# Attention: where VectorE sums the local products, in front of the products of selected keys or between them

## The diff under test

In VectorE's step the local sum moves from ahead of the layer norm's end and of both products to the place between the first and the second product. Units of 2 tiles have no second product, so there the sum stands behind the only one. No instruction is added or removed, and no wait is changed.

```diff
                     if gi and k == 5:
                         softmax_weights(before)
-                    if 2 <= k <= BLK + 2:
-                        local_sum(gi, gi % GROUPS, k - 2)
                     if gi % GROUPS == GROUPS - 1:
...
                             norm_end(it)
                     if three:
                         selected_products(*three, 0)
+                    if 2 <= k <= BLK + 2:
+                        local_sum(gi, gi % GROUPS, k - 2)
                     if three:
                         selected_products(*three, 1)
```

## The computation

```python
kc = kb.mean(3)                                   # block means
sc = einsum('bhsd,bhnd->bhsn', q, kc) * scale
top_idx = top_k(where(not_own, softmax(sc), -1.0), NSEL - 1)[1]
idx = concatenate([own_idx, top_idx], axis=-1)
sk, sv = kb[idx], vb[idx]                         # 2 blocks of 4 keys, values
sf = einsum('bhsd,bhskd->bhsk', q, sk) * scale
of = einsum('bhsk,bhskd->bhsd', softmax(sf), sv)
sw = einsum('bhsd,bhsjd->bhsj', q, kw) * scale    # this token and the one before
o = g0 * oc + g1 * of + g2 * ow
```

## Where the time went without the edit

| | |
|---|---|
| time, median of 3 (lowest to highest) | 1112.83 us (1112.27 to 1112.91) |
| the profiled execution's own time | 1113.27 us |
| its span, slowest core (all cores) | 1111.5 us (1105.4 to 1111.5) |
| TensorE matmul busy | 995.4 us, 90% |
| VectorE busy | 794.5 us, 71% |
| ScalarE busy | 786.5 us, 71% |
| GpSimd busy | 649.1 us, 58% |

### Its profile

One profiled execution on the slowest core, in us unless ns is written; L12 is line 12 of the kernel. 1 busy time (PEld: TensorE's weight loads), 2 busy tenths in 40 slices (PEclk: granted clock), 3 DMA queues, 4 the chain that ended last, 5 costly groups with the idle time before them and its releaser, 6 DMA issues. The chain is left out here.

```text
span 1111.5 us, 22554 instructions; the slowest of 8 cores (1105.4 to 1111.5 us)
## 1 busy us (share of the span) xinstructions
PE 995.4 (90%) x7452; PEld 869.0 (78%) x7548; DVE 794.5 (71%) x1576; ACT 786.5 (71%) x2522; POOL 649.1 (58%) x801
## 2 busy tenths in 40 slices
PE   4499999999999999899998899999999999519998
PEld 3288889989898988788988889898989888515443
DVE  4444877787778678767786578777877777787754
ACT  3359787878887887587966788788778967314553
POOL 2242585968587768565957568767776867521000
PEclk9779999999999999899998999999999999759999
DMA  3132133204220432022200432132112320000000
GB/s 89 29 84 65 34 87 76 60 10 98 56 52 14 94 73 55 4 56 68 67 22 3 99 80 56 28 79 64 45 40 67 72 82 1 10 19 1 6 5 10
DMA packets 39490, 54.52 MB, mean 49 GB/s; under 512 B 11280, under 2 KB 29136, under 8 KB 39248
## 3 DMA queue, kind: packets, MB, share of 16 engines
q1 hardware_dynamic: 39216, 52.78, 19.9%
q10 hardware_dynamic: 160, 0.30, 0.1%
HBM read 5.85 MB, written 1.05 MB: 6 GB/s over the span
## 5 line engine op out<-in xcount | busy, mean ns | idle before, releaser
L1165 PE MATMUL bank<-kv_part,pick 128*128 128x256 f32 x1536 | 256.7, 303 | 6.4 <-DVE k_selected L1335 5.6
L1165 PEld LDWEIGHTS bank<-kv_part,pick 128*128 128x128 f32 x1536 | 209.6, 193 | 18.2 <-issue 7.7
L1144 PEld LDWEIGHTS bank<-v_block_mean,prob_t 128*128 128x128 f32 x1536 | 189.9, 193 | 8.3 <-issue 4.6
L1144 PE MATMUL bank<-v_block_mean,prob_t 128*128 128x34 f32 x1536 | 194.0, 272 | 2.6 <-ACT prob_t L929 2.3
L1431 DVE TENSOR_REDUCE o_tok<-v_prod 128x128 f32<-128x512 f32 (+2 forms) x124 | 116.9, 948 | 80.5 <-POOL v_prod L802 64.0
L603 POOL TENSOR_TENSOR v_prod<-v_sel,exps 128x512 f32<-128x512 f32 x124 | 130.6, 1054 | 42.0 <-DVE o_tok L1431 26.2
L1322 DVE TENSOR_REDUCE c_scores<-bank 128x2 f32<-128x512 f32 (+1 forms) x192 | 131.7, 686 | 23.0 <-PE bank L1095 18.1
L760 POOL TENSOR_TENSOR v_prod<-tok_queries,tok_keys 128x256 f32<-128x256 f32 (+1 forms) x64 | 100.0, 1574 | 82.3 <-DVE exps L1375 64.4
L1335 DVE TENSOR_TENSOR k_selected<-bank,tok_queries 128x256 f32<-128x256 f32 x256 | 104.2, 418 | 52.6 <-ACT v_sel L839 52.4
L839 ACT ACTIVATE v_sel<-bank 128x256 f32<-128x256 f32 x256 | 102.2, 399 | 49.7 <-PE bank L1165 48.0
L937 ACT ACTIVATE pick<-bank 128x512 fp32r<-128x512 f32 x192 | 118.6, 618 | 7.7 <-PE bank L1130 0.8
(11 more groups left out here) (283 smaller groups left out, 2241.3 us busy)
## 6 DMA issues: line engine op xcount, KB each, us to landing
q_stack<-q_parts SPq DMA_DIRECT2D x256, 128.0 KB, 2.3
k_stack<-k_part SPq DMA_DIRECT2D x256, 32.0 KB, 1.9
prev_keys<-tok_keys SPq DMA_DIRECT2D x32, 63.5 KB
prev_values<-tok_values_gates SPq DMA_DIRECT2D x32, 63.5 KB
w_in<-attn_w SPq DMA_DIRECT2D x4, 396.0 KB, 3.6
q_parts<-moe_w SPq DMA_DIRECT2D x1, 1024.0 KB, 5.1
conv_w_raw<-conv_w SPq DMA_DIRECT2D x2, 288.0 KB, 4.6
tokens_dram<-tokens SPq DMA_DIRECT2D x2, 256.0 KB, 2.1
```

The costliest lines, as they stand in the source:

```text
L1144: last = mm(PV[:, i * VW:(i + 1) * VW], prob_t[k % 2][:, tile_cols(f * len(tiles) + i)], vc[g][:, f, head, :], start=f == 0, stop=f == nk - 1)
L1165: last = mm(GA[n % 2][:, t * 2 * GD:(t + 1) * 2 * GD], pick[k % 2][:, tile_cols(f * len(tiles) + j - tiles[0])], cols, start=f == 0 and a ...
```

## Timing with the edit

Change in run time: +0.83%.

The changed kernel takes 1124.57 us (median of 4 runs, 1122.31 to 1149.17) beside 1112.87 us for the kernel before in the same rounds. The ratio of the times is 1.0083, with a 95% interval of 1.0064 to 1.0102: slower by 9.2 us (7.1 to 11.4 us). The longest of the four runs, in which four cores had a granted clock of 0.91, is left out of this ratio but not out of the median, so the ratio is the figure to go by.

The account below looks back on a forecast made before the run. TensorE, busy for 90% of the span, was taken as the bound. Its 2.5 us gain at product waits, over half lost again to waits for the maximum, left about 1 us net: 1111.8 us, range 1108.0 to 1116.0.

Parts of the forecast that it names:

- VectorE's work per step stays the same: VectorE, every step: work unchanged by the reorder, so over half of TensorE's 2.5 us gain returns as waits for the maximum.
- pure exchange of sum and product: Step 6 on VectorE: product 0 moves from 402.96 to about 402.6, the local sum from 402.63 to about 403.0.
- GpSimd's late start: GpSimd's weighted values, which wait for the last local sum, start 0.4 us later; counted as nothing for TensorE.
- The gain at the gathers: TensorE's 6 waits for a product of selected keys each shrink by 0.41 us, gaining 2.5 us.
- the six waits: TensorE's waits for a product of selected keys between 100 and 900 us, 4.7 us together.
- The way to slower: Strongest way to slower: lost filling and GpSimd's late starts reaching TensorE, about 1117.7 us; slower by over 0.2% had chance 0.22.
- lost filling: On VectorE, the sum no longer fills time in which a product waits for its copied values, 0.52 us at 411.56.
- 12 late starts of GpSimd: GpSimd's weighted values, 12 times behind the last local sum, start late by 0.41 us each and reach TensorE.

## Looking back

### Why the prediction was wrong

I forecast 1111.8 us in a range of 1108.0 to 1116.0 us and gave slower a chance of 0.22. The kernel became 0.83% slower (9.2 us). The main cause: in step 4 of five groups the norm's last multiply on VectorE cannot run while GpSimd multiplies queries and keys, and the local sum, which can, no longer fills that time. With the sum put back ahead of the norm's end in this one step, the loss fell from 0.83% to 0.46%. The second cause is nearly as large: the last sum comes later, and moved alone it cost 0.38%.

- **"VectorE's work per step stays the same": this is the step that failed.** I took the move for a pure exchange of sum and product. In step 6 it was one: behind the maximum the product moved from 0.93 to 0.60 us and the sum from 0.60 to 0.93 us. For all other steps I added up lengths as if an instruction's length did not depend on what GpSimd does at that moment. In step 4 of the five groups the norm's multiply took 2.55 us in place of 1.69 us. In four of them the multiply of the denominators, too, took 0.63 us in place of 0.21 us, and the step became 1.16 us longer; in the fifth it became 0.73 us longer. With GpSimd's product cut from 2.37 to 1.27 us the multiply fell to 1.44 us. The warning stood in the profile before: a multiply of 128x512 that takes 0.69 us where GpSimd is idle took 1.69 us there. I had also read the diff as an exchange with the products only; that it carries the sum past the norm's end was not weighed.
- **GpSimd's late start, counted as nothing because TensorE did not wait in that stretch: wrong too.** GpSimd did start late: with the last sum alone moved its wait for that sum grew from 0.48 to 0.82 us in the group looked at. But in most groups steps 7 to 11 neither grew nor shrank on VectorE, so what came late into them came late out of them, and the next group began late. With the last sum alone moved, step 6 became 0.32 us longer per group, 4.8 us over 15 groups, and TensorE, which had not waited for VectorE's part of the keys in step 7, waited 0.4 to 0.5 us for it in five groups. That TensorE is not seen waiting in a stretch does not mean that it has time to spare there.
- **The gain at the gathers was right.** I put 2.5 us on it; TensorE's wait for products fell by 2.0 us (4.7 to 2.7 us between 100 and 900 us): four of the six waits are gone, and the two in step 6 fell by 0.32 us each (mean of all cores), near the 0.41 us that I had put. Its wait for the maximum rose by 5.1 us (10.3 to 15.4 us). I had expected over half of the gain to come back in this way; it came back more than twice over. Between these two waits in size stood a third one for VectorE that I left out, for the ends of norms (8.3 us in 4 places before, 12.3 us after); it lies in other steps than the loss above.
- **The way to slower was right in half.** I named lost filling and 12 late starts of GpSimd, for 1117.7 us. The late starts were real, and their 4.8 us is close to what I had put on them in that case. The filling that cost time was lost at another wait: not in front of a product that waits for its values, but in front of the norm's end. Products do wait more, but no cost of it shows: in step 2 of seven groups the product now waits 0.17 us for its values, and the step is as long as before, as VectorE's wait for ScalarE later in it became shorter (2.15 to 2.02 us in group 4).
- **A smaller part of the same kind:** in groups 7, 9 and 15 a norm ends in step 3, and there VectorE waits for the inverse deviation from GpSimd. The sum of 0.68 us used to stand ahead of that wait; in group 7 the wait grew from 0.25 to 0.84 us, and in all three the step became 0.43 us longer.

Not settled: step 6 of group 0 is 0.29 us longer after the change, though this group has none before it whose values could come late. Groups 7 to 10 and 15 differ between the kernels in other steps too, by up to 1.2 us. In step 4 of groups 7 and 15 the difference goes with TensorE's clock: in all six kernels the step takes 5.36 to 5.37 us on every core whose granted clock was 1.00 in step 3, and 5.9 to 6.7 us on every core where it averaged 0.80 or 0.81 there. Whether the change moves these drops of the clock is not shown. Not tried: the kernel before with the sums of steps 2, 3 and 5 alone moved, which would leave the two larger losses out; whether it would be faster is not shown.

### What to carry to other kernels

Before moving an instruction, look at what it now covers: one that stands in front of a wait, or in front of an instruction that is longer than elsewhere in the same trace, may be doing its work for free. When an instruction's length differs between places at the same shape, compare its end, not its start, with the ends of other engines' instructions; an end that stays put while the start moves is a wait that is recorded as work. And a stage that hands on every delay unchanged (here GpSimd's weighted values and VectorE's sums behind them) is on the path, even where the fullest engine is not seen waiting for it.

### What the runs showed of the hardware

- A VectorE multiply with both operands in SBUF, begun beside a GpSimd product that reads SBUF, ended 0.54 to 0.56 us after that product in step 4 of the five groups, on all 8 cores of all six kernels, whether it had started 0.38 us or 1.24 us behind the product's start and whether the product took 2.37 or 1.27 us. The records count the whole wait as VectorE's busy time, so it appears neither as idle time nor among the waits.
- A VectorE reduction with one operand was not held up: 0.94 us inside the product's time and 0.94 us outside it.
- A reduction that needs the product directly in front of it starts 0.45 us after that product's start (VectorE, step 5 of one group before: 401.25 to 401.70). With the sum between them the three took less: from 400.18 to 401.70 before, 1.52 us, and from 403.73 to 405.13 after, 1.40 us. This is what step 5 gives back, 0.12 to 0.14 us in nearly every group.
